# Layer 1 of a graph network: the nodes' leaky step as a maximum of two copies, with two PSUM banks

## The chip, the cores and the metric

The kernel runs on one core of a Trainium2 chip. Times are device microseconds of one execution; of several executions the median counts. One core has a tensor engine (PE in the profile, its weight loads PEld), a vector engine (DVE), a scalar engine (ACT), GpSimd (POOL) and SyncE (SP), which here issues DMA transfers. The tensor engine's clock is granted by a throttle at one of two levels, 2.4 GHz (1.00 in the rows) or 1.2 GHz (0.50).

## What is computed

A residual graph network over 50,000 nodes of 128 features, with 25,000 edges sorted by their target. Two layers of an edge convolution follow each other; shortened from the reference:

```python
def _edge_conv(x, src, dst, W1, b1, W2, b2):
    h = jnp.concatenate([x[dst], x[src] - x[dst]], axis=-1)
    m = _leaky(h @ W1 + b1) @ W2 + b2
    return jax.ops.segment_sum(m, dst, num_segments=N_NODES)

h = jnp.maximum(_layernorm(x, axis=-1), 0.0)
h = _edge_conv(h, src, dst, W1_0, b1_0, W2_0, b2_0)
h = _leaky(_layer_norm(h, ln_g0, ln_b0))
h = _edge_conv(h, src, dst, W1_1, b1_1, W2_1, b2_1)
h = _leaky(_layer_norm(h, ln_g1, ln_b1))
return x + h
```

`_leaky(v)` is v where v is not negative and 0.01 v elsewhere, which is the same as the maximum of v and 0.01 v. SLOPE is 0.01 in the kernel.

## The kernel before

Every engine has a program of its own, written out by hand for the whole kernel; they meet at semaphores only. A program's instructions run in the order in which they are written, so an instruction that waits holds up everything behind it on its engine. `need(engine, semaphore, n)` is a wait for the n-th signal where n is positive.

Edges are taken in 49 groups of 512 (K = 4 tiles of 128), nodes in 98 groups of 512, called windows, w = 0 to 97. Layer 0 takes about the first 630 us and layer 1 the rest. The change is in layer 1, whose loops run over steps s with a pipeline through the engines. One step of layer 1 works on one edge group in each of its stages and on two windows, 2u and 2u+1, an even and an odd one.

What happens to an edge group: GpSimd gathers the source nodes' rows of layer 0 with four indirect DMAs (L576); the tensor engine forms a product for them in bank b_h (L995); VectorE adds bank and gathered rows, the z sum (`z_rows`, named e_hidT in rows, L870), takes the leaky step of it (e_m, L875), and builds the matrix of equal targets (L743); the tensor engine sums edges with the same target (L903), clears the sum bank with a product by zeros ahead of it (L915), and multiplies by W2 (w2c, L1008, with the bias L1005); ScalarE squares and sums each row (L703) and takes the root (q_root, L713); VectorE takes the reciprocal (L855) and scales the rows (e_rows, L859); ScalarE's queue stores them to DRAM in b_rows (L489).

What happens to a window: SP's queue loads the up to 112 summed rows that fall into it (w_win, L526); VectorE builds a one-hot matrix (w_rel, w_oh, L728, L731); the tensor engine places the rows by 4 x 2 matmul passes in bank b_p (`place`, L895, seen as x8 in rows); ScalarE copies the bank to SBUF in one of two halves of e_v (`raise_nodes`, L611); VectorE takes the leaky step from that copy (`leaky_nodes`, L849) into t_ring, a ring of RT = 4 tiles whose names in rows are e_n and e_hT; GpSimd adds the node features x (L590, the result in w_out, e_zs or e_x); ScalarE's queue stores the output (L468), and the last ones at L471 and L472.

The order in one step of layer 1, on the engines that the change concerns:

- Tensor engine: spread of the edge lines (L988), the product of the z sum (L995), place of the even window, W2 with its bias (L1005, L1008, for which it waits for e_rows of an earlier group), clear (L915), sum of edges (L903), place of the odd window.
- VectorE: reciprocal (L855), e_rows (L859), leaky step of the even and then of the odd window (L849), the z sum (L870), its leaky step (L875), the matrix of equal targets (L743 twice), the one-hot matrices (L728, L731, twice).
- ScalarE: the copy of the even window, the store of rows (L489), squares (L703), copy of y (L710), root (L713), the copy of the odd window, loads of x.
- GpSimd: four gathers (L576), then the additions of the two windows (L590), which wait for the leaky steps.

Before, all windows of layer 1 go through one PSUM bank, b_p. The place of window w waits until ScalarE has copied window w-1 (`nodes_sloped` counts the copies). The copy of w waits for its place and, since e_v has two halves, for the leaky step of w-2 (`nodes_made` counts the leaky steps, and in layer 0 the 98 = NODE_GROUPS windows ahead of them). The leaky step of w waits for its copy and for GpSimd's addition of w-4 (`nodes_raised`).

Of the kernel before, what the change touches and what calls it, by code (L numbers as in the profile page):

```python
# [8 lines left out]
ALU = mybir.AluOpType  # L9
ACT = mybir.ActivationFunctionType  # L10
# [4 lines left out]
SLOPE = 0.01  # L15
HALO = 8
WIDE = P + 2 * HALO
K = 4
# [3 lines left out]
RW = 6  # L22
RO = 3
RC = 3
RH = 4
RP = 3
W = 112
# [3 lines left out]
def build(nc, x, src, dst, weights, out):  # L31

    N, D = x.shape
# [7 lines left out]
    GROUPS = EDGE_TILES // K  # L41
# [4 lines left out]
    NODE_GROUPS = NPAD // COLS  # L46
# [16 lines left out]
    with ExitStack() as ctx:  # L63
# [147 lines left out]
        t_ring = [e_n[:, c, :, :] for c in range(2)] + [e_hT[:, c, :].rearrange("p (k d) -> p k d", k=K) for c in range(2)]  # L211
        RT = 4
# [7 lines left out]
        e_v = sb("e_v", [P, 2, COLS])  # L220
        e_yn = sb("e_yn", [P, K, D])
        e_rows = sb("e_rows", [P, RP, K, D + 1])
        w_win = sb("w_win", [P, RW, K, D + 1])
        w_rel = sb("w_rel", [P, RW, K])
        w_oh = sb("w_oh", [P, RH, K, P])
# [32 lines left out]
        n_turned, scaled, leaked = sem("n_turned"), sem("scaled"), sem("leaked")  # L258
        rows_summed, rows_made, last_set = sem("rows_summed"), per_layer("rows_made"), sem("last_set")
        count_in = [sem(f"count_in_{k}") for k in range(RC)]  # L260
        m_finished, squared = sem("m_finished"), sem("squared")
        nodes_sloped, nodes_raised = sem("nodes_sloped"), sem("nodes_raised")
        rel_made, oh_made = per_layer("rel_made"), per_layer("oh_made")
        placed, nodes_made = per_layer("placed"), sem("nodes_made")
        hi_turned, hi_copied = sem("hi_turned"), sem("hi_copied")

        b_h, b_z, b_m, b_e, b_f, b_p = psum[0], psum[1], psum[2], psum[5], psum[6], psum[7]
        b_y = (psum[3], psum[4])

        def flat(bank):  # L270
            return bank[:, :, :].rearrange("p a b -> p (a b)")
# [174 lines left out]
        def need(eng, semaphore, count):  # L446
            if count > 0:
                eng.wait_ge(semaphore, count)
# [151 lines left out]
        def scalar_fast(act):  # L600
# [7 lines left out]
            def raise_nodes(w):  # L608
                act.wait_ge(placed[1], w + 1)
                act.wait_ge(nodes_made, NODE_GROUPS + max(w - 1, 0))  # L610
                nc.scalar.activation(e_v[:, w % 2, :], flat(b_p), ACT.Copy).then_inc(nodes_sloped, 1)  # L611

            def mark_last(l, r):
                if r >= RP:
# [5 lines left out]
            for s in range(STEPS[0]):  # L620
                g1, g2, t, n, r, u = s - 1, s - 2, s - 4, s - 5, s - R0, s - R0 - 4
                if active(g1):
                    act.wait_ge(shift_made, norms.index(g1) + 1)
                    need(act, hi_turned, g1)
                    for k in range(K):
                        last = nc.scalar.activation(e_n[:, 0, k, :], e_x[:, g1 % RX, 0, k, :], ACT.Identity,  # L626
                                                    bias=n_shift[:, 4 + k:5 + k], scale=n_inv[:, 4 + k:5 + k])
# [16 lines left out]
                if s in norms:  # L644
# [5 lines left out]
                                         scale=1.0 / D).then_inc(rooted[0], 1)  # L650
# [70 lines left out]
        def vector_fast(dve):  # L721
# [121 lines left out]
            def leaky_nodes(w):  # L843
                dve.wait_ge(nodes_sloped, w + 1)
                need(dve, nodes_raised, w - RT + 1)
                if w == 0:
                    dve.wait_ge(z_summed[0], GROUPS)
                p_all = e_v[:, w % 2, :].rearrange("p (k d) -> p k d", k=K)
                nc.vector.scalar_tensor_tensor(t_ring[w % RT], p_all, SLOPE, p_all, ALU.mult, ALU.max).then_inc(nodes_made, 1)  # L849

            for s in range(STEPS[1]):
                n, o, u = s - R1, s - R1 - 3, s - R1 - 5
# [28 lines left out]
        def tensor_fast(pe):  # L881

            def place(l, w):
                pe.wait_ge(oh_made[l], w + 1)
                if l == 0:
                    need(pe, nodes_made, w)
                    if w == 0:
                        pe.wait_ge(const_out, 16)
                else:
                    need(pe, nodes_sloped, w)  # L890
                    if w == 0:
                        pe.wait_ge(nodes_made, NODE_GROUPS)
                        pe.wait_ge(const_out, 32)
                for j in range(K):
                    last = nc.tensor.matmul(b_p[:, j, :], w_oh[0:W + 1, w % RH, j, :], w_win[0:W + 1, w % RW, j, 0:D], start=True,  # L895
                                            stop=True)
                last.then_inc(placed[l], 1)

# [387 lines left out]
```

## Time and profile before

| what | value |
|---|---|
| runs | 1108.49, 1095.47, 1097.09 us |
| median | 1097.09 us |
| profiled execution | 1108.52 us, span 1106.8 us |
| mean granted clock | 0.876 |
| busy, share of the span | PE 86%, DVE 75%, POOL 67%, ACT 54% |

The profiled execution is as long as the longest of the three runs, 11.4 us over the median. Its shares are means over two layers and the stretch between them, so they tell little of layer 1 alone. In rows of the timeline the columns are the start in us from the start of the span, the duration in us, the engine (q behind it: its DMA queue), the line of the code, the operation, the tiles as result<-inputs, their shapes, and the number of instructions that one row puts together; in brackets stands how long the engine sat idle before it, and what it had waited for. "issue" there means that it waited for nothing that the profile shows. Matmuls are pipelined, and their ends are modelled.

### The profile page before, as it was taken

What the parts mean: (1) busy time and instruction counts of PE and PEld (TensorE: products, weight loads), DVE (VectorE), ACT (ScalarE), POOL (GpSimd) and SP (SyncE); (2) the same over time, 40 slices, a digit from 0 to 9 for tenths busy, and PEclk for the clock granted to TensorE, in tenths of its full rate; (3) what the DMA queues carried; (4) which work ended last, traced back from release to release, by engine and by line L of the source; (5) the groups of instructions that cost most, each with busy time, mean ns of one, the idle gap of its engine ahead of it and who ended that gap; (6) DMA issues with size and microseconds to landing.
All of it is one profiled execution on the core that took longest, in us unless ns stands there. A gap on an engine that the chain in (4) does not pass through costs nothing.

```text
span 1106.8 us, 22238 instructions
## 1 busy us (share of the span) xinstructions
PE 946.9 (86%) x5903; PEld 765.1 (69%) x5903; DVE 825.6 (75%) x2329; ACT 598.2 (54%) x1632; POOL 745.0 (67%) x705
## 2 busy tenths in 40 slices
PE   1567879898898998899875499999999999999974
PEld 1355667776777777777675377788877878878763
DVE  6765777887878887887662134599979988999873
ACT  0245878887888888888872111343334333433431
POOL 4877777777777777777200275488878888888344
PEclk9977999999999999999996555698879969998865
DMA  1222568877788787778655424499979988998886
GB/s 36 79 72 75 139 163 206 213 189 202 193 205 208 211 197 204 210 197 206 160 136 143 112 63 104 118 260 243 253 204 264 251 226 231 266 252 240 230 235 177
DMA packets 336531, 204.03 MB, mean 184 GB/s; under 512 B 30729, under 2 KB 320724, under 8 KB 336404
## 3 DMA queue, kind: packets, MB, share of 16 engines
q1 hardware_dynamic: 188532, 99.85, 36.4%
q10 hardware_dynamic: 129056, 64.16, 20.1%
q0 software_dynamic: 18816, 38.57, 13.5%
q8 instruction: 49, 0.80, 0.3%
q14 instruction: 78, 0.64, 0.2%
HBM read 124.92 MB, written 77.52 MB: 183 GB/s over the span
## 4 chain that ended last, share of the span: by engine, by line
PE 29%; POOL 27%; issue 21%; DVE 9%; ACT 6%; DMA 5%; SPq 3%; DVEq 0%; POOLq 0%; ACTq 0%
POOL e_x L576 14%; POOL e_x L569 13%; PE psum L903 7%; PE psum L895 7%; PE psum L1008 6%; PE psum L995 3%; DMA b_rows<-e_rows 2%; PE psum L1005 2%; SPq L526 2%; DMA e_x<-in_x,src_cols 2%; DVE e_rows L859 1%; DVE e_same L743 1%; ACT e_n L626 1%; DVE e_hidT L870 1%; PE psum L915 1%
## 5 line engine op out<-in xcount | busy, mean ns | idle before, releaser
L576 POOL DMA_INDIRECT e_x<-h_rows,src_cols x196 | 215.6, 1100 | 153.8 <-DMA h_rows<-w_out 92.5
L895 PE MATMUL psum<-w_win,w_oh 113*128 113x128 f32 x1568 | 246.0, 308 | 31.0 <-ACT w_out L606 19.7
L895 PEld LDWEIGHTS psum<-w_win,w_oh 113*128 113x128 f32 x1568 | 226.2, 222 | 37.3 <-issue 29.9
L576 POOL DMA_INDIRECT e_x<-in_x,src_cols x196 | 202.9, 1035 | 59.7 <-issue 58.2
L569 POOL DMA_INDIRECT e_x<-in_x,dst_idx x196 | 193.7, 988 | 73.4 <-issue 58.5
L903 PE MATMUL psum<-e_same,e_m 128*128 128x136 f32 (+2 forms) x1168 | 192.0, 314 | 0.0
L903 PEld LDWEIGHTS psum<-e_same,e_m 128*128 128x128 f32 x1168 | 169.0, 219 | 25.0 <-issue 24.1
L611 ACT ACTIVATE e_v<-psum 128x512 f32<-128x512 f32 x98 | 58.6, 598 | 184.9 <-PE psum L895 153.4
L731 DVE TENSOR_TENSOR w_oh<-node_iota,w_rel 112x512 f32<-112x512 f32 x196 | 141.9, 724 | 6.7
L792 DVE BATCH_NORM_STATS2 n_stats<-e_x 128x6 f32<-128x128 f32 x392 | 80.7, 279 | 69.2 <-DMA e_x<-in_x,src_cols 67.9
L703 ACT ACTIVATE e_yn<-psum 128x128 f32<-128x128 f32 x196 | 51.6, 278 | 114.7 <-PE psum L1008 113.0
L1008 PE MATMUL psum<-w2c,e_yT 128*128 128x128 f32 x392 | 107.2, 360 | 0.0
L875 DVE SCALAR_TENSOR_TENSOR e_m<-e_hidT 128x512 f32<-128x512 f32 x49 | 93.8, 1915 | 1.7
L626 ACT ACTIVATE e_n<-e_x,n_shift,n_inv 128x128 f32<-128x128 f32 x196 | 80.5, 490 | 0.7 <-DVE n_shift L826 0.5
L606 ACT ACTIVATE w_out<-psum 128x512 f32<-128x512 f32 x98 | 58.3, 595 | 35.7 <-PE psum L895 16.1
L657 ACT ACTIVATE e_yn<-psum,n_shift,n_inv 128x128 f32<-128x128 f32 x196 | 73.7, 462 | 6.4 <-DVE n_shift L826 5.6
L1008 PEld LDWEIGHTS psum<-w2c,e_yT 128*128 128x128 f32 x392 | 65.8, 211 | 14.9
L728 DVE TENSOR_SCALAR w_rel<-w_win,group_neg 112x4 f32<-112x4 f32 x196 | 50.2, 256 | 29.6 <-DMA w_win<-b_rows 29.5
L962 PEld LDWEIGHTS psum<-w,e_h1T 128*128 128x128 f32 x392 | 52.3, 196 | 24.9 <-issue 19.6
L995 PE MATMUL psum<-w1d,e_h1T 128*128 128x128 f32 x392 | 66.8, 322 | 0.0
L995 PEld LDWEIGHTS psum<-w1d,e_h1T 128*128 128x128 f32 x392 | 56.4, 222 | 15.1 <-issue 15.1
L949 PE MATMUL psum<-ident,e_n 128*128 128x128 f32 x196 | 32.0, 288 | 38.8 <-ACT e_hT L636 38.8
(163 smaller groups left out, 1684.0 us busy)
## 6 DMA issues: line engine op xcount, KB each, us to landing
w_win<-b_rows SPq DMA_DIRECT2D x784, 56.4 KB
h_rows<-w_out SPq DMA_DIRECT2D x98, 256.0 KB
e_line<-dst_lines SPq DMA_DIRECT2D x49, 288.0 KB
b_rows<-e_rows SPq DMA_DIRECT2D x49, 258.0 KB
b_rows<-e_rows ACTq DMA_DIRECT2D x49, 258.0 KB
e_x<-in_x ACTq DMA_DIRECT2D x49, 256.0 KB, 4.1
out<-e_x ACTq DMA_DIRECT2D x49, 256.0 KB, 4.9
w_out<-in_x ACTq DMA_DIRECT2D x36, 256.0 KB, 3.6
```

The costliest lines, as they stand in the source:

```text
L569: pool.indirect_dma_start(e_x[:, slot, 0, k, :], None, table, bass.IndirectOffsetOnAxis(dst_idx[:, g * K + k:g * K + k + 1], 0)).then_inc( ...
L576: pool.indirect_dma_start(e_x[:, slot, 1, k, :], None, table, bass.IndirectOffsetOnAxis(src_cols[:, g * K + k:g * K + k + 1], 0)).then_inc ...
L611: nc.scalar.activation(e_v[:, w % 2, :], flat(b_p), ACT.Copy).then_inc(nodes_sloped, 1)
L626: last = nc.scalar.activation(e_n[:, 0, k, :], e_x[:, g1 % RX, 0, k, :], ACT.Identity, bias=n_shift[:, 4 + k:5 + k], scale=n_inv[:, 4 + k: ...
L657: last = nc.scalar.activation(e_yn[:, k, :], b_e[:, k, :], ACT.Identity, bias=n_shift[:, k:k + 1], scale=n_inv[:, k:k + 1])
L731: nc.vector.tensor_tensor(w_oh[0:W, w % RH, :, :], node_iota[0:W, :, :], w_rel[0:W, w % RW, :].unsqueeze(2).to_broadcast([W, K, P]), ALU.i ...
L792: of_x = nc.vector.bn_stats(n_stats[:, 4 + 4 * c + k, :], e_x[:, s % RX, c, k, :])
L875: nc.vector.scalar_tensor_tensor(e_m[:, s % RM, :, :], z_rows[:, :, :], SLOPE, z_rows[:, :, :], ALU.mult, ALU.max).then_inc(hid_made[1], 1)
L895: last = nc.tensor.matmul(b_p[:, j, :], w_oh[0:W + 1, w % RH, j, :], w_win[0:W + 1, w % RW, j, 0:D], start=True, stop=True)
L903: return nc.tensor.matmul(flat(b_y[bank % 2])[:, at:at + hi - lo], e_m[:, g % RM, k, :], e_same[:, g % RM, k, lo:hi], start=False, stop=stop)
L995: last = nc.tensor.matmul(b_h[:, k, :], e_h1T[:, s, k * P:k * P + P], w1d[1][:, :], start=True, stop=True)
L1008: last = nc.tensor.matmul(b_e[:, k, :], e_yT[:, k * P:k * P + P], w2c[:, :], start=False, stop=True)
```

## The change

Layer 1's leaky step is written in another way. ScalarE's copy of a window to e_v is scaled by SLOPE, so that e_v holds 0.01 v. VectorE takes the maximum of the PSUM bank, which still holds v, and of e_v: an operation of two tensors, one in PSUM, in place of an operation that reads e_v twice. The bank is now read until the leaky step is done. Odd windows of layer 1 get a second bank, b_f, which layer 0 uses and layer 1 before did not. The place of window w waits for the leaky step of w-2, the last one that used its bank, and no longer for the copy of w-1. At the first window it also waits until layer 0 is through with b_f (`rows_made[0]`, `scaled`). The waits of the copy, of the leaky step and of GpSimd are the same as before; so is the order of instructions on every engine.

```diff
+        def place_bank(l, w):
+
+            return b_f if l == 1 and w % 2 == 1 else b_p
+
...
-                nc.scalar.activation(e_v[:, w % 2, :], flat(b_p), ACT.Copy).then_inc(nodes_sloped, 1)
+                nc.scalar.activation(e_v[:, w % 2, :], flat(place_bank(1, w)), ACT.Copy, scale=SLOPE).then_inc(nodes_sloped, 1)
...
-                p_all = e_v[:, w % 2, :].rearrange("p (k d) -> p k d", k=K)
-                nc.vector.scalar_tensor_tensor(t_ring[w % RT], p_all, SLOPE, p_all, ALU.mult, ALU.max).then_inc(nodes_made, 1)
+                nc.vector.tensor_tensor(t_ring[w % RT], place_bank(1, w)[:, :, :], e_v[:, w % 2, :].rearrange("p (k d) -> p k d", k=K),
+                                        ALU.max).then_inc(nodes_made, 1)
...
-                    need(pe, nodes_sloped, w)
+                    pe.wait_ge(nodes_made, NODE_GROUPS + max(w - 1, 0))
                     if w == 0:
-                        pe.wait_ge(nodes_made, NODE_GROUPS)
+                        pe.wait_ge(rows_made[0], GROUPS)
+                        pe.wait_ge(scaled, GROUPS)
                         pe.wait_ge(const_out, 32)
                 for j in range(K):
-                    last = nc.tensor.matmul(b_p[:, j, :], w_oh[0:W + 1, w % RH, j, :], w_win[0:W + 1, w % RW, j, 0:D], start=True,
+                    last = nc.tensor.matmul(place_bank(l, w)[:, j, :], w_oh[0:W + 1, w % RH, j, :], w_win[0:W + 1, w % RW, j, 0:D], start=True,
                                             stop=True)
```

## Rows read from the trace of the kernel before

**Rows 1.** Busy us by stretch: PE, PEld, DVE, ACT, POOL (instructions), clock, DMA share, GB/s.
```profile
620.00:700.00 80.00, 69.77 (x253) 51.82 (x253) 26.48 (x64) 11.34 (x58) 47.01 (x48) 0.50 0.33 84
...
800.00:900.00 100.00, 99.49 (x605) 80.74 (x605) 91.33 (x174) 36.74 (x155) 83.64 (x71) 0.88 0.91 244
```

**Rows 2.** Timeline of one step in the middle, GpSimd: first and fourth gather, additions.
```profile
840.14 1.24 POOL L576 DMA_INDIRECT e_x<-h_rows,src_cols  x1 [0.16 <-issue]
...
844.50 1.17 POOL L576 DMA_INDIRECT e_x<-h_rows,src_cols  x1 [0.30 <-issue]
...
845.69 2.49 POOL L590 TENSOR_TENSOR e_x<-e_n,e_x 128x512 f32<-128x512 f32 x2
```

**Rows 3.** Timeline of the same step, VectorE: leaky pair, z sum and its leaky step.
```profile
844.16 1.29 DVE L849 SCALAR_TENSOR_TENSOR e_n<-e_v 128x512 f32<-128x512 f32 x2
...
845.36 0.69 DVE L870 TENSOR_TENSOR e_hidT<-psum,e_x 128x512 f32<-128x512 f32 x1
...
846.08 2.65 DVE L875 SCALAR_TENSOR_TENSOR e_m<-e_hidT 128x512 f32<-128x512 f32 x1
```

**Rows 4.** L875 from 640 to 720 us (min/median/max ns), and a fourth gather alone.
```profile
L875 DVE SCALAR_TENSOR_TENSOR e_m<-e_hidT x9: 691/692/1068, 644.0 to 718.7; 128x512 f32<-128x512 f32 x9
...
807.69 0.94 POOL L576 DMA_INDIRECT e_x<-h_rows,src_cols  x1 [0.30 <-issue]
```

**Rows 5.** Timeline of VectorE: z sums, once in each step (four of them).
```profile
734.76 0.68 DVE L870 TENSOR_TENSOR e_hidT<-psum,e_x 128x512 f32<-128x512 f32 x1
...
792.15 0.68 DVE L870 TENSOR_TENSOR e_hidT<-psum,e_x 128x512 f32<-128x512 f32 x1
...
939.55 0.69 DVE L870 TENSOR_TENSOR e_hidT<-psum,e_x 128x512 f32<-128x512 f32 x1
...
1029.69 0.69 DVE L870 TENSOR_TENSOR e_hidT<-psum,e_x 128x512 f32<-128x512 f32 x1
```

**Rows 6.** Timeline of the tensor engine: one wait, one even place, three clears.
```profile
791.09 0.22 PE L1005 MATMUL psum<-bias_rows,e_count 3*128 3x128 bf16 x1 [0.51 <-DVE e_rows L859]
...
839.88 0.39 PE L915 MATMUL psum<-zero_row 1*128 1x512 bf16 x1
...
844.02 1.06 PE L895 MATMUL psum<-w_win,w_oh 113*128 113x128 f32 x8
...
847.31 0.39 PE L915 MATMUL psum<-zero_row 1*128 1x512 bf16 x1
...
856.35 0.39 PE L915 MATMUL psum<-zero_row 1*128 1x512 bf16 x1
```

**Rows 7.** Busy us by stretch, as rows 1: a stretch of low clock.
```profile
793.85:810.92 17.07, 17.07 (x69) 14.36 (x70) 13.43 (x28) 4.69 (x23) 13.13 (x12) 0.50 0.71 184
```

**Rows 8.** Groups by line: count, busy us, mean ns, idle us before and releasers.
```profile
L870 DVE TENSOR_TENSOR e_hidT<-psum,e_x 128x512 f32<-128x512 f32 x49 | 33.6, 686 | 41.7 <-PE psum L995 25.8 <-DMA e_x<-h_rows,src_cols 15.6
...
L849 DVE SCALAR_TENSOR_TENSOR e_hT<-e_v 128x512 f32<-128x512 f32 x48 | 30.9, 684 | 2.1 <-ACT e_v L611 2.1
```

**Rows 9.** Timeline of the same step: ScalarE's root and the reciprocal that reads it.
```profile
841.47 0.33 ACT L713 ACTIVATE q_root<-q_sum,eps_col 128x4 f32<-128x4 f32 x1
...
842.92 0.17 DVE L855 RECIPROCAL q_inv<-q_root 128x4 f32<-128x4 f32 x1
```

**Rows 10.** Timeline of the drain, all engines: window 88 and the last four.
```profile
1067.86 2.05 PE L895 MATMUL psum<-w_win,w_oh 113*128 113x128 f32 x8 [0.78 <-ACT e_v L611]
...
1068.18 1.28 DVE L849 SCALAR_TENSOR_TENSOR e_hT<-e_v 128x512 f32<-128x512 f32 x2
...
1069.95 0.38 ACTq L489 DMA_DIRECT2D b_rows<-e_rows  x1
...
1091.43 1.29 DVE L849 SCALAR_TENSOR_TENSOR e_hT<-e_v 128x512 f32<-128x512 f32 x2
...
1093.53 2.05 PE L895 MATMUL psum<-w_win,w_oh 113*128 113x128 f32 x8 [1.01 <-ACT e_v L611]
...
1096.24 1.04 DVE L849 SCALAR_TENSOR_TENSOR e_n<-e_v 128x512 f32<-128x512 f32 x1 [1.85 <-ACT e_v L611]
```

## The prediction

> **What bounds the kernel now.** I read the busy time by stretch first, to see where the changed work lies and whether any engine has room there. Layer 1 runs from about 632 us to the end. For 80 us near its start TensorE has the lower clock (0.50), in the middle TensorE is busy all the time (99.49 of 100 us, clock 0.88), and VectorE and GpSimd lie not far below it, with 91 and 84 us [rows 1]. A full TensorE does not yet mean that TensorE sets the pace, so I then read the timeline of one step engine by engine.
>
> GpSimd never stops in a step: its first of four gathers starts at 840.14, its two additions end at 848.18, and the gaps ahead of its instructions are 0.16 to 0.30 us long and end at nothing but issue [rows 2]. With the gap of 0.16 ahead of the next gather that is 8.20 us, and it is the step of VectorE too: from the z sum at 734.76 to that at 792.15 there are 7 steps of 8.20, from 939.55 to 1029.69 there are 11 of 8.19 [rows 5]. VectorE isn't full in it. Its multiply-and-maximum over e_hidT takes 2.65 us at 846.08 [rows 3], while nine of them around the start of the layer take 0.69 in the median [rows 4]. It is started and stands still: the two additions of GpSimd run from 845.69 to 848.18, and it ends 0.55 us after them, at 848.73. So the ring is: GpSimd's additions hold VectorE, VectorE's work of the next step follows, and GpSimd, which has no gap, sets the length.
>
> TensorE's own step, between two clears of its sum bank, is 7.43 us at the 2.4 GHz level (from 839.88 to 847.31) and 9.04 in every third step (to 856.35), when its clock is at 1.2 GHz for some microseconds [rows 6]. The mean is (2 x 7.43 + 9.04) / 3 = 7.97, which is 0.22 us below GpSimd's 8.19. So TensorE gains on the others until it has to wait: at 791.09 it stood 0.51 us for VectorE's e_rows [rows 6]. Just behind that the clock stays at 1.2 GHz for 17 us (793.85 to 810.92, granted 0.50) [rows 7], and there is a second such stretch a hundred microseconds later. The 17 steps from 792.15 to 939.55, in which both lie, take 147.4 us [rows 5]; at 8.19 they would take 139.2. So a stretch costs 4.1 us.
>
> **The change part by part.** No instruction moves on any engine; only one VectorE operation, one scale, one bank and one wait differ.
>
> The scale on ScalarE's copy: the same instruction over the same tile, and ScalarE is busy 37 of 100 us [rows 1], so nothing; if it were slower by a tenth of a microsecond, the copy still has 1 us of room before the leaky step of its pair.
>
> The VectorE operation itself: scalar_tensor_tensor over e_v alone takes 684 ns, the sum that already reads a PSUM bank and an SBUF tile of the same 128x512 takes 686 ns [rows 8]. So nothing is won or lost on VectorE's own duration, 98 times 2 ns.
>
> What it does to GpSimd is where I look for the gain. The leaky pair starts at 844.16 and runs to 845.45 [rows 3]. The fourth gather of the step, 844.50, lies beside it and takes 1.17 us [rows 2]. At 807.69, in a step where VectorE has no leaky step beside it, the same fourth gather takes 0.94 [rows 4]. The difference, 0.23 us, I put down to a port that the two engines use in turn. The z sum, with one input from PSUM, starts at 845.36 and takes 0.69 us [rows 3], although an addition of GpSimd runs from 845.69 on beside it [rows 2]. It is not lengthened. So the exclusion comes with two SBUF inputs, and a maximum of bank and SBUF copy should leave it. The Trainium skill says the same, "SBUF — State Buffer", section "SBUF: two separate sides": VectorE with two SBUF inputs and a GpSimd operation that reads SBUF shut each other out for a whole instruction; by this rule the leaky step would no longer hold GpSimd at all, and the trace agrees with 2.65 against 0.69.
>
> So GpSimd's step goes from 8.19 to 7.96. TensorE's mean of 7.97 is then as long, so no more than 0.22 us per step can come out. Of the 35 steps from 734.76 to 1029.69 some 25 lie outside the long stretches of low clock (7 and 11 of them above, and 7 of the 17 between): 25 x 0.22 = 5.5 us at most, 0 at least (if the gather's length has another cause). Two engines of equal mean, of which one has steps of 7.43 and 9.04, never run quite without waits for each other. VectorE's room against TensorE is about 1.1 us (ScalarE's root is written at 841.80, the reciprocal that reads it starts at 842.92 [rows 9]), and 1.1 us is what a step of 9.04 lacks against 7.96. I take two thirds, -3.7 us.
>
> The wait of place. Before, group w could be placed when ScalarE had copied w-1; now when VectorE's leaky step of w-2 is done. With two banks this is earlier where TensorE is the late one, but in the paced steps VectorE is: place of the even group ran at 844.02 [rows 6], and the leaky step that now releases it ends at 844.85 (the pair starts at 844.16, one takes 0.69 [rows 3]). TensorE will stand there for up to 0.8 us; in the mean for what its step lacks to the pace, 0.5 at the 2.4 GHz level. Queued behind it are the matmuls of w2c, then ScalarE's squares and the root, then VectorE's reciprocal of the next step. Their room of 1.1 us covers it, so the wait costs nothing in the paced steps; without that cover it would be 0.5 us in each of some 35 steps. The wait for e_rows ahead of w2c goes, since e_rows stands ahead of the leaky pair on VectorE.
>
> The clock. That one wait was followed by 4.1 us of loss. Whether waits at another place, shorter and in most steps, are followed by it too, no row shows: the regular falls every third step come with no idle time ahead of them. Bounds: both stretches go (-8.2), none (0), or more come (a rival below). I take a quarter, -2.0 us.
>
> The drain. From 1060 us the steps have no edges left and everything hangs on the window groups, one behind the other. Place at 1067.86 started right after a copy; now it waits for the leaky step that began at 1068.18 and ends at 1068.87, 1.1 us later with the 0.14 of the signal. Behind it stand ScalarE's copy and, behind that, the store of the last rows (1069.95) [rows 10], which the last window loads need. So 1.1 us go on the path. At the end, place of window 96 has to wait for the leaky step of 94, which starts at 1091.43 and ends at 1092.12; place of 97 no longer waits for a copy. So two places of 2.05 follow each other from 1092.25 to 1096.35, where the last one ended at 1095.58: 0.8 later. The last leaky step, 1.04 long beside an addition [rows 10], goes to 0.69. Sum: 1.1 + 0.8 - 0.4 = +1.5 us; bounds +0.4 (the store is covered by other loads) and +2.5.
>
> **Sum:** -3.7 - 2.0 + 1.5 = -4.2 us. The profiled execution took 1108.5 us, so 1104.3 by its own measure. The median of the runs is 1097.1, 11.4 less, and I carry the difference over: 1092.9, 1093 rounded.
>
> **The rivals.** *The clock falls more often (slower).* TensorE now idles briefly at place in most steps, and the row at 791.09 is one idle piece with 17 us of low clock behind it. Against it: the falls every third step had none ahead. If the fall came in every second step, TensorE's mean would be 8.24; 35 steps x 0.05 + 1.5 = +3.2, 1100. From there on it decides the sign. If it came in every step, 9.04: 35 x 0.85 + 1.5 = +31, 1128. In between, five more stretches of 4.1 us: 1097.1 + 20.5 + 1.5 = 1119. The Trainium skill has such a case, "TensorE: Matmul & The Clock Gate", section "A second HAM failure mode: psum-queue depth-cycling": a kernel that goes round its PSUM banks idles so often between groups that the clock swings. By this rule the change would be slower; no row here shows it yet.
>
> *The leaky step is not what lengthens the gather (no change).* Then steps stay at 8.19 and the drain costs 1.5: 1098.6. For it speaks that only few gathers without a leaky step beside them can be compared.
>
> *Both long stretches of low clock go too (more gain).* TensorE no longer runs into e_rows, the wait that stood ahead of one of them: -5.5 - 8.2 + 1.5 = -12.2, 1085. If the low clock of the layer's first 80 us [rows 1] shortened as well, some 20 us could go.
>
> **How the numbers follow.** Forecast (1088 to 1098): 0.45. No change: 0.22. Both stretches go: 0.15. Clock falls more often: 0.18, of which 0.06 beyond 2%. About 2% is what a measurement of this kernel can tell from no change; here that is 1075 and 1119. Below 1075 lies a third of the gain case, 0.05; above 1119, 0.06; between, 0.89. The range from 1081 to 1107 takes the forecast, no change, two thirds of the gain case, and half of the slower one; the three runs of before alone lie 13 us apart, so it is no narrower.
>
> **What the profile would show.** Right: the fourth gather at 0.94 in every step, steps near 7.97 in the middle, leaky steps of 0.69 throughout, TensorE idle at place with VectorE's leaky step as releaser and no wait ahead of the matmuls of w2c. Wrong: gathers still 1.17; granted clock under 0.88 between 700 and 1000 us; VectorE's reciprocal waiting for the root, which would mean that place's wait is no longer covered.

## The result and the profile after

The changed kernel takes 1093.8 us (median of 20 executions, 1089.85 to 1098.99); the kernel before, beside it, 1103.26 (1095.47 to 1115.59). The ratio is 0.9923, 95% interval 0.9898 to 0.9949, so it is about 8.5 us faster. A later comparison on another occasion gave 0.9945 (0.9906 to 0.9984). Ratios leave out disturbed executions, so they don't always equal the ratio of the medians beside them.

The forecast was 1093, with 4.2 us of gain. The time came out almost to the microsecond, but for a reason of luck: the gain was twice the one worked out, and the kernel before is 6 us slower over twenty executions than over the three that I started from.

The lines of the changed kernel stand three to five higher than before (the leaky step of the nodes is L852, place L900, the z sum L874, e_m L879, the gather L580, the addition L594). Busy time by stretch, columns as in [rows 1]:

```profile
640.00:700.00 60.00, 57.76 (x220) 42.25 (x220) 23.03 (x57) 10.29 (x56) 38.99 (x40) 0.56 0.39 95
700.00:800.00 100.00, 99.92 (x607) 81.17 (x605) 84.63 (x179) 36.69 (x155) 75.99 (x65) 0.88 0.84 222
800.00:900.00 100.00, 99.79 (x637) 80.44 (x636) 91.00 (x186) 38.45 (x158) 86.61 (x75) 0.93 0.96 253
900.00:1000.00 100.00, 97.50 (x643) 77.64 (x643) 96.77 (x189) 39.59 (x168) 86.14 (x76) 0.98 0.98 260
```

TensorE is no longer busy all the time in the last of them, and its clock is higher: 0.93 and 0.98 where [rows 1] had 0.88. The start of the layer is as it was, near 1.2 GHz. One step near the end of the middle, which GpSimd paces, in the timeline:

```profile
944.96 0.94 POOL L580 DMA_INDIRECT e_x<-h_rows,src_cols  x1 [0.30 <-issue]
945.45 1.13 PE L900 MATMUL psum<-w_win,w_oh 113*128 113x128 f32 x8 [0.32 <-DVE e_hT L852]
945.93 2.49 POOL L594 TENSOR_TENSOR e_x<-e_hT,e_x 128x512 f32<-128x512 f32 x2
946.53 2.44 DVE L879 SCALAR_TENSOR_TENSOR e_m<-e_hidT 128x512 f32<-128x512 f32 x1
...
952.60 1.28 DVE L852 TENSOR_TENSOR e_n<-psum,e_v 128x512 f32<-128x512 f32 x2
952.94 0.94 POOL L580 DMA_INDIRECT e_x<-h_rows,src_cols  x1 [0.31 <-issue]
```

The fourth gather takes 0.94 us beside a leaky pair, where it took 1.17 [rows 2]; from one to the next, 944.96 to 952.94, is 7.98. GpSimd still has no gap but issue, and e_m still waits for the additions (2.44). Between 700 and 1030 us, 23 gathers lie beside a leaky step for more than 0.6 us, and all take 0.94 or 0.95 us. TensorE stands 0.32 us at place, released by VectorE's leaky step. TensorE's waits between 705 and 1025 us (total, times, longest):

```profile
PE psum L900 <- DVE e_n L852: 1.8, 6, 0.3
PE psum L900 <- DVE e_hT L852: 1.5, 5, 0.3
```

The wait for e_rows of [rows 6] is gone. All eleven waits lie between 937 and 1018 us. From 711 to 912 us TensorE waits for nothing and is busy 200.71 of 201 us (its row stands with the rivals below). Steps there are 7.4 to 7.8 or 9.0 us long, as TensorE's own were before the change [rows 6], and VectorE waits for ScalarE's root, which hangs on TensorE. VectorE's z sums, and its waits between 713 and 912 us:

```profile
720.55 0.68 DVE L874 TENSOR_TENSOR e_hidT<-psum,e_x 128x512 f32<-128x512 f32 x1
...
727.99 0.68 DVE L874 TENSOR_TENSOR e_hidT<-psum,e_x 128x512 f32<-128x512 f32 x1
...
737.02 0.69 DVE L874 TENSOR_TENSOR e_hidT<-psum,e_x 128x512 f32<-128x512 f32 x1
```
```profile
DVE q_inv L859 <- ACT q_root L717: 8.3, 12, 0.8
```

So TensorE sets the pace first, and GpSimd, which waits for VectorE's leaky steps for only 2.2 us there, lies just under it; near the end of the middle GpSimd sets it. The z sums at the ends of the middle, 38 steps apart:

```profile
713.06 0.69 DVE L874 TENSOR_TENSOR e_hidT<-psum,e_x 128x512 f32<-128x512 f32 x1
...
1017.62 0.68 DVE L874 TENSOR_TENSOR e_hidT<-psum,e_x 128x512 f32<-128x512 f32 x1
```

38 steps take 304.56 us, 8.01 each: 8.03 in the first 27 (to 929.86), 7.98 in the last 11. Before, the same 38 steps (from 710.45 to the last of [rows 5], 1029.69) took 319.24. So the middle gives 14.7 us in this pair of profiles. Of this, 2.6 us go ahead of the middle (it begins at 713.06 instead of 710.45) and 0.8 behind it (77.9 us from 1017.62 to the span's end of 1095.5, against 77.1). 14.7 - 2.6 - 0.8 = 11.3 is the difference of the spans. The profiled execution of before stands 5.3 us over the median of its kernel and that of the changed kernel 3.5 over its own, so this pair shows some 2 us more than the medians do.

### The profile page after: what moved, and what is told of

The parts are those of the page before. It is cut to its first block, busy times and chain, and to the rows that moved or that the text cites. A ratio compares the mean times of both kernels' runs of the same rounds, so it can differ in the third digit from the quotient of the medians.

```text
span 1095.5 us, 22239 instructions
## 1 busy us (share of the span) xinstructions
PE 922.4 (84%) x5903; PEld 744.8 (68%) x5903; DVE 807.6 (74%) x2329; ACT 597.7 (55%) x1632; POOL 739.0 (67%) x705
## 4 chain that ended last, share of the span: by engine, by line
PE 34%; POOL 26%; issue 17%; DVE 7%; ACT 6%; DMA 6%; SPq 3%; ACTq 0%; POOLq 0%; DVEq 0%
POOL e_x L580 14%; POOL e_x L573 12%; PE psum L900 8%; PE psum L908 7%; PE psum L1013 6%; PE psum L1000 4%; DMA e_x<-in_x,src_cols 2%; PE psum L1010 2%; SPq L530 2%; ACT e_n L630 2%; DMA b_rows<-e_rows 1%; PE psum L993 1%; PE psum L920 1%; DVE e_rows L863 1%; DVE e_same L747 1%
## 5 line engine op out<-in xcount | busy, mean ns | idle before, releaser
L580 POOL DMA_INDIRECT e_x<-h_rows,src_cols x196 | 208.6, 1064 | 152.3 <-DMA h_rows<-w_out 91.9
L900 PE MATMUL psum<-w_win,w_oh 113*128 113x128 f32 x1568 | 234.3, 299 | 40.6 <-ACT w_out L610 20.7
L900 PEld LDWEIGHTS psum<-w_win,w_oh 113*128 113x128 f32 x1568 | 215.1, 213 | 47.5 <-issue 31.7
L580 POOL DMA_INDIRECT e_x<-in_x,src_cols x196 | 205.2, 1047 | 59.8 <-issue 58.8
L908 PE MATMUL psum<-e_same,e_m 128*128 128x136 f32 (+2 forms) x1168 | 182.4, 304 | 0.0
L908 PEld LDWEIGHTS psum<-e_same,e_m 128*128 128x128 f32 x1168 | 160.6, 210 | 24.3 <-issue 20.5
L879 DVE SCALAR_TENSOR_TENSOR e_m<-e_hidT 128x512 f32<-128x512 f32 x49 | 81.0, 1653 | 1.7
L940 PE MATMUL psum<-w,e_hidT 128*128 128x128 f32 x392 | 57.8, 295 | 12.9 <-DVE e_hidT L844 12.9
L874 DVE TENSOR_TENSOR e_hidT<-psum,e_x 128x512 f32<-128x512 f32 x49 | 33.6, 685 | 40.9 <-PE psum L1000 21.1
L1000 PE MATMUL psum<-w1d,e_h1T 128*128 128x128 f32 x392 | 63.7, 312 | 0.0
```

What stands on the lines that cost most here:

```text
L580: pool.indirect_dma_start(e_x[:, slot, 1, k, :], None, table, bass.IndirectOffsetOnAxis(src_cols[:, g * K + k:g * K + k + 1], 0)).then_inc ...
L879: nc.vector.scalar_tensor_tensor(e_m[:, s % RM, :, :], z_rows[:, :, :], SLOPE, z_rows[:, :, :], ALU.mult, ALU.max).then_inc(hid_made[1], 1)
L900: last = nc.tensor.matmul(place_bank(l, w)[:, j, :], w_oh[0:W + 1, w % RH, j, :], w_win[0:W + 1, w % RW, j, 0:D], start=True, stop=True)
L908: return nc.tensor.matmul(flat(b_y[bank % 2])[:, at:at + hi - lo], e_m[:, g % RM, k, :], e_same[:, g % RM, k, lo:hi], start=False, stop=stop)
L1000: last = nc.tensor.matmul(b_h[:, k, :], e_h1T[:, s, k * P:k * P + P], w1d[1][:, :], start=True, stop=True)
```

## The experiments

Two theories stood at the start. A: the operand in PSUM lets go of GpSimd, and that sets the pace; the wait of place and the second bank are what this costs. B: the second bank with its new wait brings the gain, by keeping TensorE from running ahead. The first three runs take the change apart. Each edit is shown against the changed kernel, unless the text says otherwise; "..." stands for lines left out.

### Two banks, the old leaky step

```diff
-                nc.scalar.activation(e_v[:, w % 2, :], flat(place_bank(1, w)), ACT.Copy, scale=SLOPE).then_inc(nodes_sloped, 1)
+                nc.scalar.activation(e_v[:, w % 2, :], flat(place_bank(1, w)), ACT.Copy).then_inc(nodes_sloped, 1)
...
-                nc.vector.tensor_tensor(t_ring[w % RT], place_bank(1, w)[:, :, :], e_v[:, w % 2, :].rearrange("p (k d) -> p k d", k=K),
-                                        ALU.max).then_inc(nodes_made, 1)
+                p_all = e_v[:, w % 2, :].rearrange("p (k d) -> p k d", k=K)
+                nc.vector.scalar_tensor_tensor(t_ring[w % RT], p_all, SLOPE, p_all, ALU.mult, ALU.max).then_inc(nodes_made, 1)
...
-                    pe.wait_ge(nodes_made, NODE_GROUPS + max(w - 1, 0))
+                    need(pe, nodes_sloped, w - 1)
                     if w == 0:
+                        pe.wait_ge(nodes_made, NODE_GROUPS)
```

> Two banks, but the old leaky step (VectorE reads e_v twice, ScalarE's copy unscaled), and place of window w waits only for the copy of w-2. Theory A (gathers are lengthened by the leaky step's two SBUF inputs): the fourth gather stays at 1.17 us, steps at 8.19 us, TensorE runs ahead into its wait for e_rows, and the stretches of 17 us at low clock stay: within 4 us of the kernel before. Theory B (the second bank brings the gain): as the changed kernel, 8 us faster than before.

Measured: 1100.81 us, ratio to the kernel before 1.0008 (0.9967 to 1.0049). No change. The timeline of one step (VectorE's leaky pair, GpSimd's fourth gather), and two z sums, 29 steps apart:

```profile
855.54 1.28 DVE L853 SCALAR_TENSOR_TENSOR e_n<-e_v 128x512 f32<-128x512 f32 x2
...
855.88 1.16 POOL L580 DMA_INDIRECT e_x<-h_rows,src_cols  x1 [0.30 <-issue]
```
```profile
742.04 0.68 DVE L874 TENSOR_TENSOR e_hidT<-psum,e_x 128x512 f32<-128x512 f32 x1
...
979.69 0.68 DVE L874 TENSOR_TENSOR e_hidT<-psum,e_x 128x512 f32<-128x512 f32 x1
```

The gather is back at 1.16 (32 of 34 gathers beside a leaky step take 1.15 to 1.17), and a step is 237.65 / 29 = 8.19. So the gather's length hangs on the operands of the leaky step: theory A, and the second bank alone is worth nothing. TensorE runs into its wait for e_rows again, five times in the middle, and behind the last of them lies one long stretch of low clock (granted 0.51 from 981 to 998 us):

```profile
978.63 0.23 PE L1011 MATMUL psum<-bias_rows,e_count 3*128 3x128 bf16 x1 [0.47 <-DVE e_rows L863]
```

### Two banks, the new wait, the old leaky step

```diff
-                nc.vector.tensor_tensor(t_ring[w % RT], place_bank(1, w)[:, :, :], e_v[:, w % 2, :].rearrange("p (k d) -> p k d", k=K),
-                                        ALU.max).then_inc(nodes_made, 1)
+                p_all = e_v[:, w % 2, :].rearrange("p (k d) -> p k d", k=K)
+                nc.vector.scalar_tensor_tensor(t_ring[w % RT], p_all, SLOPE, p_all, ALU.mult, ALU.max).then_inc(nodes_made, 1)
```

ScalarE's copy is unscaled here too, as in the run above; all else is the changed kernel.

> Two banks and the changed kernel's wait of place for the leaky step of w-2, but the old leaky step with two SBUF inputs. Theory A1 (the long stretches of low clock end because TensorE now stands briefly at place in every step, whatever the leaky step reads): fourth gather 1.17 us, steps 8.19, no stretch of 17 us: about 7 us faster than before. Theory A2 (they end because GpSimd's faster step lets TensorE no longer gain on the others): steps 8.19 and stretches of 17 us as before, within 3 us of before.

Measured: 1109.43 us, ratio 1.0086 (1.0046 to 1.0126): slower than before, which neither expected. There is no stretch of 17 us, as A1 said, but steps are not 8.19 either. The timeline of VectorE's z sums:

```profile
841.24 0.68 DVE L874 TENSOR_TENSOR e_hidT<-psum,e_x 128x512 f32<-128x512 f32 x1
...
848.03 0.68 DVE L874 TENSOR_TENSOR e_hidT<-psum,e_x 128x512 f32<-128x512 f32 x1
...
858.30 0.68 DVE L874 TENSOR_TENSOR e_hidT<-psum,e_x 128x512 f32<-128x512 f32 x1
```

6.79 and 10.27 in turn, 8.53 in the mean. What makes every second step long is this, in the timeline of GpSimd and VectorE:

```profile
856.06 2.33 DVE L853 SCALAR_TENSOR_TENSOR e_hT<-e_v 128x512 f32<-128x512 f32 x1 [0.35 <-ACT e_v L615]
...
856.54 1.28 POOL L594 TENSOR_TENSOR e_x<-e_hT,e_x 128x512 f32<-128x512 f32 x1
```

The odd leaky step waits 0.35 us for its copy and begins while GpSimd's fourth gather still runs (855.37 to 856.53). GpSimd's addition of the even window follows at once (856.54 to 857.82), and the leaky step, though begun 0.48 us ahead of it, takes 2.33 us instead of 0.69 and ends 0.57 us after it. This happens 17 times between 700 and 1030 us, always in the tiles e_hT, which hold the pair of every second step. In the groups by line, all 48 leaky steps on e_hT, even and odd windows together, have a mean of 1266 ns:

```profile
L853 DVE SCALAR_TENSOR_TENSOR e_hT<-e_v 128x512 f32<-128x512 f32 x48 | 60.3, 1266 | 7.0 <-ACT e_v L615 7.0
```

I read it so: the new wait takes from TensorE the lead that it had before, and when a stretch at the lower clock follows, place of the odd window (1.91 us at 853.48, against 1.06 at the higher clock) and its copy are late, which costs 1.64 us with two SBUF inputs. That TensorE's lost lead is the first cause is argued, not shown by a run of its own. TensorE's wait at place and the clock behind it, in the timeline and by stretch:

```profile
847.66 1.13 PE L900 MATMUL psum<-w_win,w_oh 113*128 113x128 f32 x8 [0.35 <-DVE e_n L853]
```
```profile
852.20:855.50 3.30, 3.30 (x15) 3.02 (x15) 3.20 (x10) 0.91 (x5) 2.39 (x4) 0.50 0.75 167
855.60:869.20 13.60, 13.24 (x89) 10.35 (x88) 13.08 (x22) 5.13 (x23) 11.70 (x10) 1.00 0.95 264
869.30:872.60 3.30, 3.30 (x15) 3.00 (x15) 3.20 (x10) 0.90 (x5) 2.38 (x4) 0.50 0.66 149
```

TensorE stands at place once in two steps (17 times in the middle), and the clock falls to 1.2 GHz once in two steps, some microseconds behind it; this repeats itself through the whole middle. The kernel before has the late odd leaky step three times there (2.04 to 2.07 us), each time at the end of a stretch of low clock. The changed kernel has the same lateness now and then. In its timeline, GpSimd's additions and the odd leaky step:

```profile
841.37 2.50 POOL L594 TENSOR_TENSOR e_x<-e_n,e_x 128x512 f32<-128x512 f32 x2
841.40 0.69 DVE L852 TENSOR_TENSOR e_n<-psum,e_v 128x512 f32<-128x512 f32 x1 [1.00 <-ACT e_v L615]
```

0.69 us beside the addition, after a wait of even 1.00. So the two halves of the change belong together: by the ratios the two banks with the new wait cost 9 us, and the operand in PSUM brings some 18 against it (0.9923 against 1.0086, taken on two occasions).

### One bank, the new leaky step

```diff
-            return b_f if l == 1 and w % 2 == 1 else b_p
+            return b_p
...
-                    pe.wait_ge(nodes_made, NODE_GROUPS + max(w - 1, 0))
+                    pe.wait_ge(nodes_made, NODE_GROUPS + w)
```

> The changed leaky step, but all windows in one PSUM bank, so place of window w waits for the leaky step of w-1. Theory A (the maximum that reads the bank frees GpSimd's gathers, and the second bank is what pays for the longer hold of the bank): the fourth gather takes 0.94 us as in the changed kernel, but the even leaky step, place of the odd window (1.06 us), its copy (0.60) and the odd leaky step follow each other, so a step is 9 us or more and the time 1130 us or more. Theory B (the second bank does nothing, the operand in PSUM brings it all): as the changed kernel, 1090 to 1099 us.

Measured: 1342.61 us, ratio 1.2233 (1.2164 to 1.2302). Theory A, and far past its bound of 1130. VectorE's timeline:

```profile
735.29 0.69 DVE L874 TENSOR_TENSOR e_hidT<-psum,e_x 128x512 f32<-128x512 f32 x1 [1.27 <-PE psum L1000]
...
743.88 0.68 DVE L852 TENSOR_TENSOR e_hT<-psum,e_v 128x512 f32<-128x512 f32 x1
747.42 0.69 DVE L852 TENSOR_TENSOR e_hT<-psum,e_v 128x512 f32<-128x512 f32 x1 [2.86 <-ACT e_v L615]
749.39 0.69 DVE L874 TENSOR_TENSOR e_hidT<-psum,e_x 128x512 f32<-128x512 f32 x1 [1.27 <-PE psum L1000]
```

A step is 14.10 us, and 12.06 in every fourth or fifth. Between the leaky steps of a pair VectorE waits 2.86 us for place of the odd window and its copy, and TensorE's mean granted clock over the run falls to 0.73 (0.876 before). So with this order of instructions the operand in PSUM is a heavy loss with one bank.

### Filling TensorE's idle time

```diff
-                    for k in range(K):
+                    for k in (0, 1, 0, 1, 2, 3):
                         last = nc.tensor.matmul(b_h[:, k, :], e_h1T[:, s, k * P:k * P + P], w1d[1][:, :], start=True, stop=True)
```

This and the next runs put redundant work on TensorE, to see what its idle time and the low clock have to do with each other.

> The changed kernel, with two of the four products of the z sum formed twice in each step (0.58 us more TensorE work per step at the 2.4 GHz level, same results), which fills the time that TensorE stands at place: its step is 8.02 us at the high level. Theory A (where TensorE idles a little in each step the granted clock stays at 1.00, where it is always busy it falls every third step): between 700 and 1000 us the clock is near 0.9 throughout, steps are 8.5 us or more in the mean, about 20 us slower than the changed kernel. Theory B (idle time and the falls have nothing to do with each other): the clock stays at 1.00 after 900 us as in the changed kernel, steps near 8.02, about 2 us slower than the changed kernel.

Measured: 1082.53 us, ratio 0.9882 (0.9811 to 0.9953). Both theories said that it would be slower than the changed kernel, and it isn't, although it has more work: its median lies 11 us lower, on another occasion, while the intervals of the two ratios overlap. Neither theory had the place where the time went. Busy time by stretch:

```profile
640.00:700.00 60.00, 58.72 (x392) 46.10 (x392) 44.26 (x99) 19.63 (x96) 47.60 (x48) 1.00 0.61 161
...
800.00:900.00 100.00, 100.00 (x678) 82.18 (x677) 89.08 (x187) 38.13 (x159) 85.21 (x75) 0.97 0.94 250
```

Between 640 and 700 us the clock is 1.00 instead of 0.56, and steps there are 6.1 us instead of 9.9. In the middle TensorE is always busy, the clock still falls now and then, and 38 steps (from 681.57 to 1001.99) take 320 us, 16 more than in the changed kernel. That is near the 20 of theory A; but the clock there is no lower than in the changed kernel (0.90, 0.97 and 0.93 in the three stretches from 700 to 1000 us, against 0.88, 0.93 and 0.98), so the loss is TensorE's longer step (7.88 us at the higher clock, against 7.43), and the run does not show that idle time keeps the clock up.

### The extra products at the start only

```diff
-                    for k in range(K):
+                    for k in ((0, 1, 0, 1, 2, 3) if s < 10 else range(K)):
```

> The changed kernel, with two of the four z products formed twice in the first 10 steps of layer 1 only (same results). Theory A (at the start of layer 1 the clock stays at 1.2 GHz because TensorE, though always busy there, does too little; more products bring 2.4 GHz, as in the run with two more products in all steps): no steps of 9.9 us after 640 us, and the middle as in the changed kernel, 8.0 us per step: about 20 us faster than the changed kernel, 1074 us. Theory B (the early start at the high clock in that run was chance): as the changed kernel, 1090 to 1099 us.

Measured: 1083.96 us, ratio 0.9813 (0.9765 to 0.9861): by the medians, about half of the 20 us that theory A expected over the changed kernel. In the profiled execution, the slowest of its six, the low clock of the start came back for 27 us:

```profile
654.58:681.88 27.30, 27.30 (x102) 20.70 (x101) 8.81 (x24) 4.80 (x27) 19.86 (x21) 0.50 0.43 100
```

The middle (701.60 to 1007.42, 38 steps) takes 305.8 us, as in the changed kernel.

> The kernel before, with the same two products formed twice in the first 10 steps of layer 1. If the gain of the change lies in the middle of the layer (8.40 us per step against 8.02, about 14 us by the two profiles), it is the same when both start at the high clock: this one about 20 us faster than the kernel before, near 1083 us, and 8 to 14 us slower than the changed kernel with the same early products. If the gain of the change hangs on where the low clock of the start ends, the two come out within 3 us of each other.

This one has the same line in the kernel before. Measured: 1090.79 us, ratio 0.9889 (0.9836 to 0.9942); the changed kernel with it is 6.8 us faster by the medians, short of the 8 to 14 expected, and 0.9813 / 0.9889 = 0.992 is the ratio of the change itself. This points to a gain that does not hang on the start of the layer, but the two intervals overlap, so by time alone it isn't shown. The profile of this run, the fastest of its six (1079.79 us), says more: it is the old leaky step without a single stretch of 17 us. Its z sums at the ends of the middle, 38 steps apart, and TensorE's waits between 705 and 1025 us:

```profile
700.97 0.68 DVE L870 TENSOR_TENSOR e_hidT<-psum,e_x 128x512 f32<-128x512 f32 x1
...
1012.20 0.68 DVE L870 TENSOR_TENSOR e_hidT<-psum,e_x 128x512 f32<-128x512 f32 x1
```
```profile
PE psum L1005 <- DVE e_rows L859: 2.8, 6, 0.5
PE psum L895 <- ACT e_v L611: 0.8, 1, 0.8
```

311.23 us, 8.19 per step. So the 319.24 of the kernel before are 311.2 by GpSimd's pace and 8.0 by two stretches of low clock; the change's 304.56 against 311.23 is pace alone, 6.7 us. And TensorE stood six times for e_rows here, without a long stretch behind any of them.

### One more product in every step

```diff
-                    for k in range(K):
+                    for k in (0, 0, 1, 2, 3):
```

> The changed kernel, with one of the four z products formed twice in every step (0.29 us more TensorE work at the 2.4 GHz level: a step of 7.73 us, still under GpSimd's 7.97). Theory A (the falls of the clock come where TensorE does too little, and GpSimd sets the pace at 7.97): start at the high clock, no or few falls in the middle, steps of 7.97, near 1073 us. Theory B (the falls come where TensorE is always busy): falls as before the change every third step, TensorE's mean 8.3 us, so the middle 10 us longer than in the changed kernel.

Measured: 1097.21 us as the median of all six, with the widest scatter of all (1084.35 to 1116.54). The ratio of 0.9865 (0.9800 to 0.9929) leaves out the three longest, from 1105.73 up, so the times do not tell whether this is faster or slower than the changed kernel. In the profiled execution, the fastest of the six:

```profile
900.00:1000.00 100.00, 99.92 (x658) 81.45 (x658) 88.44 (x183) 37.91 (x158) 84.08 (x74) 0.95 0.95 251
```

TensorE is always busy, and the clock falls on. 38 steps from 700.67 to 1013.88 take 313.2 us, 8.7 more than in the changed kernel, near the 10 that theory B said. So extra work in the middle does not stop the falls.

### More at the start, and the change once more

```diff
-                    for k in range(K):
+                    for k in ((0, 1, 2, 3, 0, 1, 2, 3) if s < 10 else range(K)):
```

> The changed kernel, with all four z products formed twice in the first 10 steps of layer 1 (same results). If it is the amount of TensorE's work there that brings the high clock, twice the dose of the run with two of them makes it surer: no step of 9.9 us after 650 us, start of the layer 20 us shorter than in the changed kernel, 1072 to 1080 us. If the dose doesn't matter or its work costs as much as it brings, 1084 us or more, as with two.

Measured: 1077.51 us (1072.96 to 1081.06), ratio 0.9809 (0.9772 to 0.9846), the best of all and 18 us faster than the changed kernel beside it. The start of the layer, by stretch:

```profile
640.00:700.00 60.00, 59.20 (x376) 47.17 (x375) 33.97 (x83) 15.75 (x81) 44.09 (x43) 0.93 0.50 121
```

Clock 0.93, steps of 6.54 us in spite of the doubled products, and the middle of 38 steps takes 304.6 us (694.37 to 998.96).

> The changed kernel once more, beside the run above on the same chip: 1093 us as before, 9 us faster than the kernel before; in the middle of layer 1 steps of 8.0 us in the mean and no stretch of 17 us at low clock, as in its first profile. If the missing stretches of that profile were chance, one or two of them are back and the middle takes 4 to 8 us more than 305 us for 38 steps.

Measured: 1095.86 us, ratio 0.9945 (0.9906 to 0.9984). Its z sums at the ends of the middle:

```profile
711.38 0.69 DVE L874 TENSOR_TENSOR e_hidT<-psum,e_x 128x512 f32<-128x512 f32 x1
...
1015.66 0.68 DVE L874 TENSOR_TENSOR e_hidT<-psum,e_x 128x512 f32<-128x512 f32 x1
```

304.28 us for 38 steps, no long stretch: as in the first profile. The gain over the kernel before is 6 us by this ratio, where 9 was expected.

## Why the prediction was right

**What bounds the kernel: right.** Before the change, GpSimd's row of gathers and additions sets the step, and VectorE stands behind it in e_m. With the fourth gather at 0.94 the step that GpSimd paces is 7.98; 7.96 was worked out. That TensorE's mean is then as long came true as well: it sets the first 27 of the 38 steps, 8.03 in the mean, where 7.97 was worked out. The runs with the old leaky step in two banks (8.19) and with the new one (7.98) show that the operands do it. By the Trainium skill ("SBUF — State Buffer", "SBUF: two separate sides") a VectorE operation with two SBUF inputs and a GpSimd operation that reads SBUF exclude each other for a whole instruction. The traces agree on both sides of the collision: 2.33 us for the odd leaky step with two SBUF inputs beside an addition, 0.69 with one input from PSUM. By the same section the one that starts first goes through; here the leaky step had begun 0.48 us ahead of the addition, beside a gather, and the addition still took its usual 1.28 us while the leaky step stood.

**The term of the pace: right in mechanism, mis-sized.** It was put at -3.7, and is -6.7 (311.23 to 304.56 us over 38 steps). Most of the miss is the count: 25 steps were taken, where all 38 gain once the long stretches are gone; two thirds of 0.22 us over 38 steps would be 5.6. The rest is "I take two thirds": 0.18 of the 0.22 us came out per step. TensorE and GpSimd of equal mean cost each other little here, because they take turns: 8.03 where TensorE sets the pace and 7.98 where GpSimd does.

**The term of the clock: too small, and its reason not shown.** It was put at -2.0, a quarter of two long stretches. Both profiles of the changed kernel have none, so against the profiled execution of before it was -8.0; how many such stretches the other executions of before had isn't seen, and the medians differ by 9 us in place of 11. The fastest executions of the two kernels, 1095.47 and 1089.85, lie 5.6 us apart, about what pace and drain give without any long stretch (-6.7 + 0.8, an estimate from the profiles). That TensorE no longer runs into e_rows is right, and so is that place's wait takes its place. But the wait for e_rows can't be all of the cause of a long stretch. The three profiles with the old leaky step and the old pace (the kernel before, two banks, early products in the kernel before) hold 3, 5 and 6 such waits in the middle and 2, 1 and 0 long stretches. Each stretch has a wait just ahead of it, and 11 waits have no stretch behind them. What else has to come together stays open, and so does whether the change always removes the stretches: its two profiles hold neither such a wait nor a stretch.

**The wait of place: half right.** It was told to cost nothing, being covered by 1.1 us of room, 0.5 us in the mean; it is 0.3 us in the steps that GpSimd paces, and VectorE waits for the root once there, 0.8 us between 913 and 1028 us. In the steps before that the reciprocal does wait for the root, 12 times, which the prediction had named as a sign of being wrong; but TensorE has no wait at place there, so it is TensorE's own length and not the new wait that VectorE feels. But the run with the old leaky step shows what the step missed: the wait also takes away TensorE's lead, and then the odd window's copy comes late into GpSimd's addition. That costs 9 us unless the leaky step has left the exclusion. In the changed kernel it has, so the sum held; the argument that covered it was not the one that mattered.

**The drain: right.** The store of the last rows was to come 1.1 us later. In the changed kernel's timeline:

```profile
1055.99 1.12 DVE L863 SCALAR_TENSOR_TENSOR e_rows<-psum,q_inv,g_row 128x128 f32<-128x128 f32 x4
...
1057.85 3.75 PE L900 MATMUL psum<-w_win,w_oh 113*128 113x128 f32 x16 [1.91 <-DVE e_hT L852]
...
1059.94 0.38 ACTq L493 DMA_DIRECT2D b_rows<-e_rows  x1
```

Place of window 88 waits 1.91 us for the leaky step, and the store is issued 2.83 us after the last e_rows (1057.11). Before, the last e_rows stood in the timeline so:

```profile
1067.13 1.12 DVE L859 SCALAR_TENSOR_TENSOR e_rows<-psum,q_inv,g_row 128x128 f32<-128x128 f32 x4
```

It ended at 1068.25 and the store was issued at 1069.95 [rows 10], 1.70 later; so the store comes 1.13 us later, as worked out. The pairs of places then go faster than one by one (3.75 us for two and 0.84 of wait, against twice 2.83). But the windows behind them wait for their loads: VectorE stands 3.06 and 3.42 us for w_win, and so place stands 7.64 us at 1076.69. The drain as a whole is 0.8 us longer in the pair of profiles, where +1.5 with bounds of 0.4 and 2.5 was told.

**The rivals.** That the leaky step is not what lengthens the gather falls with 1.16 against 0.94. That the clock falls more often did not come: 0.88, 0.93 and 0.98 in the three stretches from 700 to 1000 us, against 0.88. The Trainium skill's case of a kernel that goes round its PSUM banks ("TensorE: Matmul & The Clock Gate", "A second HAM failure mode: psum-queue depth-cycling") is not what the changed kernel shows: it idles at place in the steps that GpSimd paces, and the clock doesn't fall there at all (by stretch):

```profile
711.00:912.00 201.00, 200.71 (x1274) 162.57 (x1274) 180.88 (x372) 77.62 (x325) 172.01 (x149) 0.92 0.94 250
913.00:1028.00 115.00, 111.59 (x745) 88.22 (x744) 111.56 (x218) 44.67 (x184) 92.00 (x79) 1.00 0.96 255
```

With the old leaky step and the same wait the clock did fall behind each idle piece of some 0.35 us, so these runs do not settle in either direction what idle time does to the clock. The third rival, that both long stretches go, is what the pair of profiles shows (-14.7 in the middle); the medians lie between it and the forecast. Its chance of 0.15 looks low afterwards, though what makes a stretch isn't known.

## What to carry to other kernels

Where VectorE and GpSimd are both busy, look at each VectorE operation with two SBUF inputs: here it lengthened a gather that GpSimd issued beside it from 0.94 to 1.16 us, and one that came late beside a GpSimd addition stood still until the addition was done. Reading one input from the PSUM bank where it lies anyway removed both here, but it holds the bank longer, so it wants a second bank (1.22 times the time of before without one). What can be won ends at the engine with the next longest step, here TensorE at 8.03 against 7.98. And a term that an argument puts at "covered" should be tried with the cover removed: here the new wait without the new operand made the kernel slower.

## What was not expected of the hardware

TensorE can be busy all the time in the profile, where the ends of matmuls are modelled, and still stay at the lower clock. The repeated run of the changed kernel, by stretch:

```profile
640.00:700.00 60.00, 60.00 (x214) 43.57 (x214) 22.99 (x57) 10.29 (x56) 38.62 (x40) 0.50 0.38 93
```

Busy 60.00 of 60 us at a granted clock of 0.50, with steps of 9.91 us. Doubling the four products of the z sum in the first ten steps, which is work for nothing, brought the clock to 0.93 there, the steps to 6.54, and the kernel from 1095.86 to 1077.51 us on the same chip. With two doubled products the low clock came back for 27 us in the profiled execution. From 632 to 700 us the mean granted clock is 0.50 to 0.55 in the six profiles of kernels without extra products, and 0.73 to 0.97 in the five with them. The same work added in every step did not stop the falls of the clock in the middle.
